# Another assignment of nodes to partitions in the first layer of a graph network

## The edit

In the first layer, partition p of tile a holds node 4p + a of the group, in all groups but the last one. So x, WX, the four tables and the new rows are moved with the four tiles of a partition in one run of 2048 B. The pair blocks are read with a stride of four nodes. The counts of turns and steps are loaded from on-chip memory with `value_load`, which carries its bounds.

```diff
             else:
                 v = t[g * GN:(g + 1) * GN, :] if isinstance(g, int) else t[bass.ds(g * GN, GN), :]
-            return v.rearrange("(a p) f -> p a f", a=A)
+            if isinstance(g, int) and g == NG - 1:
+                return v.rearrange("(a p) f -> p a f", a=A)
+            return v.rearrange("(p a) f -> p a f", a=A)
+
+        def tile_nodes(at, a):
+
+            return slice((NG - 1) * GN + a * P, (NG - 1) * GN + (a + 1) * P) if at.last else bass.DynSlice(at.g * GN + a, P, A)
...
-            return loaded(eng.engine, step_total[0:1, 0:1], 1, STEPS + NG, "the kernel writes one of two numbers",
-                          STEPS + TAIL_STEPS)[0]
+            return eng.value_load(step_total[0:1, 0:1], min_val=STEPS + TAIL_STEPS, max_val=STEPS + NG)
...
-            scattered = loaded(mybir.EngineType.SP, turns_by[0:1, 3:5], 2, TURNS * 16, "sixteen for each turn")
+            scattered = [sp.value_load(turns_by[0:1, i:i + 1], min_val=0, max_val=TURNS * 16) for i in (3, 4)]
...
-                                     PAIR_BLOCKS[h][bass.ds((at.g * A + a) * P, P), :, F_W0 * HALF:(F_W0 + 1) * HALF]
+                                     PAIR_BLOCKS[h][tile_nodes(at, a), :, F_W0 * HALF:(F_W0 + 1) * HALF]
...
-                halves = loaded(pe.engine, turns_by[0:1, 0:3], 3, TURNS // 2 + 1, "half of the turns each")
-                scattered = loaded(pe.engine, turns_by[0:1, 3:4], 1, TURNS * 16, "sixteen for each turn")[0]
+                halves = [pe.value_load(turns_by[0:1, i:i + 1], min_val=0, max_val=TURNS // 2 + 1) for i in range(3)]
+                scattered = pe.value_load(turns_by[0:1, 3:4], min_val=0, max_val=TURNS * 16)
```

## The computation

```python
def _L0_gnn_ref(node_features, edge_index, edge_values, W, b):
    row, col = (edge_index[0], edge_index[1])
    vals = jnp.where(row != col, edge_values, jnp.zeros_like(edge_values)) ** 2
    wx = node_features @ W.T + b
    messages = vals[:, None] * wx[col]
    temp = jax.ops.segment_sum(messages, row, num_segments=n_nodes)
    return wx * temp
...
x = _layernorm(x + _L0_gnn_ref(x, edge_index, edge_weight, L0_gnn_W, L0_gnn_b), axis=-1)
...
```

## Where the time went without the edit

| | |
|---|---|
| time, median of 3 runs | 12,613.94 us (12,610.46 to 12,633.85) |
| span of the profiled execution | 12,620.5 us |
| TensorE matmul busy | 9,549.9 us (76%) |
| GpSimd busy | 8,923.1 us (71%) |
| VectorE busy | 4,897.8 us (39%) |
| DMA share, 70 to 250 us | 0.88, 299 GB/s |
| DMA share, 3330 to 3770 us | 0.85, 185 GB/s |
| granted TensorE clock, 70 to 250 us | 0.55 |
| granted TensorE clock, 3330 to 3770 us | 0.82 |

### Its profile

The page is one execution under the profiler, slowest core; times in us unless marked ns, Lnnn a source line. Parts: engine busy times, 40 slices in busy tenths (PEclk is TensorE's granted clock), DMA queues, the critical chain, the costliest instruction groups (busy, mean ns, idle before and its releaser), DMA issues. The chain is left out here.

```text
span 12620.5 us, 166294 instructions
## 1 busy us (share of the span) xinstructions
PE 9549.9 (76%) x37162; PEld 5843.8 (46%) x37163; DVE 4897.8 (39%) x18947; ACT 1738.7 (14%) x4396; POOL 8923.1 (71%) x8364
## 2 busy tenths in 40 slices
PE   5777777788767777655555666589997999879997
PEld 3444444322465555534344444444444544445554
DVE  3333333455324333333334444433333333334443
ACT  1111111222221000000000111011110000012221
POOL 1888888877306777677776777677776777767776
PEclk6555555677788998777776877799998999989998
DMA  8999999899985555344444555488885888767775
GB/s 299 228 220 222 221 221 220 143 116 113 161 185 125 121 120 120 90 109 109 110 103 109 143 141 144 113 250 254 256 253 159 257 255 254 221 183 235 236 231 152
DMA packets 2877824, 2271.86 MB, mean 180 GB/s; under 512 B 1207763, under 2 KB 2650960, under 8 KB 2877494
## 3 DMA queue, kind: packets, MB, share of 16 engines
q1 hardware_dynamic: 2402300, 1630.55, 43.5%
q0 software_dynamic: 443536, 623.45, 25.9%
q10 hardware_dynamic: 31722, 15.04, 0.4%
HBM read 1536.88 MB, written 760.24 MB: 182 GB/s over the span
## 5 line engine op out<-in xcount | busy, mean ns | idle before, releaser
L1774 PE MATMUL bank<-work 128*128 128x512 f32 x4704 | 2139.9, 598 | 157.4 <-DMA work<-t_pairs 108.7
L1149 POOL DMA_INDIRECT ring<-t_types,stage x1692 | 1602.5, 947 | 661.4 <-issue 504.0
L1124 POOL DMA_INDIRECT t_sums<-ring,stage x1124 | 1743.7, 1551 | 438.3 <-issue 252.9
L2373 DVE TENSOR_TENSOR acc<-acc,bank 128x128 f32 x1686 | 481.9, 286 | 3826.3 <-PE bank L1794 3731.0
L1149 POOL DMA_INDIRECT ring<-t_x,stage x1128 | 1081.5, 959 | 922.3 <-ACT stage L1343 584.4
L1794 PE MATMUL bank<-ring 128*128 128x128 f32 x6768 | 1071.9, 308 | 637.7 <-DMA ring<-t_x,stage 307.4
L1794 PEld LDWEIGHTS bank<-ring 128*128 128x128 f32 x6768 | 966.5, 215 | 1009.1 <-issue 486.3
L1774 PEld LDWEIGHTS bank<-work 128*128 128x128 f32 x4704 | 853.6, 191 | 1032.6 <-issue 894.3
L2396 DVE TENSOR_SCALAR ring<-iota_f,meta_low 128x128 f32<-128x128 f32 x4496 | 1015.5, 306 | 1.8 <-DVE acc L2411 1.3
L1149 POOL DMA_INDIRECT more_rows<-t_types,stage x840 | 827.1, 985 | 255.9 <-issue 253.8
L1649 PE MATMUL bank<-aux 128*128 128x128 f32 x2248 | 528.0, 411 | 549.1 <-ACT aux L1275 548.8
(11 more groups left out here) (397 smaller groups left out, 14478.4 us busy)
## 6 DMA issues: line engine op xcount, KB each, us to landing
work<-t_pairs SPq DMA_DIRECT2D x588, 1024.0 KB, 6.0
t_pairs<-acc SPq DMA_DIRECT2D x560, 640.0 KB
work<-t_pairs SPq DMA_DIRECT2D x588, 256.0 KB, 4.0
t_types<-work SPq DMA_DIRECT2D x208, 512.0 KB, 7.4
work<-t_types SPq DMA_DIRECT2D x294, 256.0 KB
aux<-t_pairs SPq DMA_DIRECT2D x196, 256.0 KB, 4.9
work<-t_x SPq DMA_DIRECT2D x110, 256.0 KB
ring<-t_types,stage POOLq DMA_INDIRECT x1692
```

The costliest lines, as they stand in the source:

```text
L1124: pool.indirect_dma_start(TAB[k], bass.IndirectOffsetOnAxis(ap=stage[:, u:u + 1], axis=0), msg[:, u, :], None, compute_op=ALU.add).then_in ...
L1149: pool.indirect_dma_start(gathered[par][u], None, table, bass.IndirectOffsetOnAxis(ap=stage[:, par * U + u:par * U + u + 1], axis=0)).then ...
L1774: mm = pe.matmul(o, dense_t[:, tile, k_ * D:(k_ + 1) * D], dense_b[:, half, :, k_ * HALF:(k_ + 1) * HALF], start=first and k_ == 0, stop=e ...
L2373: v.tensor_tensor(into, into, bank[q][:, 0:P], ALU.add).then_inc(added, 1)
```

## On the chip

Faster: a run takes 0.55% less time than it did.

The changed kernel took 12,551.24 us (median of 4 runs, 12,543.71 to 12,558.50) against 12,616.51 us for the kernel before in the same comparison: a ratio of 0.9945 with a 95% interval of [0.9933, 0.9958]. The profiled executions span 12,556.8 and 12,620.5 us, 63.7 us apart. From line 566 of the old kernel on, the lines of the new one are 5 higher (old L1740 is new L1745).

The account below looks back on a forecast made before the run. The prediction took 512 B runs to slow two stretches, the WX pass (waiting for its stores) and the sums pass (looping through row loads): 12,614 - 33 - 35 = 12,546 us, range 12,500 to 12,592.

Parts of the forecast that it names:

- compute setting the pace: WX pass: with 2048 B runs a group's packets take 3.1 us, so compute of about 5 us a group sets the pace.
- The WX term: WX pass, about 70 to 245 us: lists some 26 us earlier, end of WX some 40; 33 us taken off.
- cap the gain: WX pass: the 25 MB attribute copy ahead on q1, whose bytes do not shrink, limits the gain; 33 us taken.
- The sums term: Sums pass: store and six row loads fall from 6.1 to 5.1 us; 1.4 us a group taken, 35 us over 25 groups.
- the guess: Sums pass: 512 B packets may cost more beside the pair reads, so 1.4 us a group was taken.
- What was expected to cost nothing: Sums pass pair reads keep 256 B pieces and only stride further apart; asserted count loads, once a pass, cost about 0.
- the forecast's way to a slower kernel: Sums pass: pair reads four rows apart land 2 us a tile later, 200 us added, near 12,750 us; slower 0.03.

## Looking back

### Why the prediction held, and where its terms were off

The forecast was 12,546 us (12,500 to 12,592), and 12,551 us was measured. It had two terms, 33 us from the WX pass and 35 us from the sums pass. The traces show 34 us and 22 us for them, and 8 us more in passes whose code did not change. So both stages gained by the mechanism forecast. The second term was too large by 13 us, one step of the first (compute setting the pace) failed, and that the total came within 5 us of the forecast is in part luck.

**The main cause.** The larger part of the gain, 33.8 us, is made in the first 250 us. The WX pass loads and stores through one DMA queue while the zeroing of the tables and the attribute copy fill the other with packets of 2 to 2.5 KB. The two queues take turns, so a 512 B packet had to wait for a large one: with only the count loads changed, one queue moved 4,438 small packets between 110 and 150 us while the other moved 4,747 large ones. With runs of 2048 B a group has a quarter of the packets. TensorE makes the last products for VectorE's lists only after the last WX group, and that group came at 205.4 us instead of 239.3 us. So the first scatter came at 246.8 us instead of 280.6 us. With the long runs in the WX pass alone the kernel gained 0.29% [0.18%, 0.41%]. That small packets are not slow by themselves here was shown by shortening the rival instead: with the attribute copy in 512 B runs, a WX group of 512 B runs took 4.7 us instead of 9.1 us.

**The WX term, 33 us.** The forecast multiplied 64 packets an engine by 129 ns, the mean times of one packet of either queue from 70 to 250 us added up (27 + 102 ns), and got 8.3 us a group. That averaged over three phases of the kernel before. Worked out for each phase alone, the same step comes near what was measured:

| us | beside the WX queue | ns a packet, others + WX | 64 turns, us | measured us a group |
|---|---|---|---|---|
| 84 to 104 | zeroing, 2048 B runs | 80 + 26 | 6.8 | 6.7 |
| 112 to 169 | attribute copy, 2560 B runs | 118 + 28 | 9.3 | 9.5 |
| 169 to 204 | the copy, and GpSimd's gathers for the lists on a third queue (1,280 packets of 3.3 KB) | 117 + 155 + 27 | 19.1 | 14.3 and 21.1 |

From 208 us on, the copy had ended and the last groups took as little as 2.6 us. In the changed kernel the forecast let compute of about 5 us a group set the pace. That held only up to about 95 us; from 98 to 205 us a group took 5.6 us, and ScalarE still waited 80.5 us for its stores. The shifts were forecast as 26 us at the first product for the lists and 40 us at the end of the pass, and came out as 33 and 34 us. The forecast's 33 us lay between its two values, one too small and one too large, so that it came so near is luck too.

The forecast also said that the attribute copy on the sync engine's queue would cap the gain, and this was half right. The next store on that queue now takes 10.3 us instead of 4.9 us before the loads behind it are issued, and the first node load is only 24.7 us early. But those loads had slack: TensorE's first product of the slot pass moved by 33.8 us (265.1 to 231.3 us). The cap was reached where the WX pass ended still earlier, at 193.5 us, with the long runs in the WX pass alone: there TensorE waited 8.13 us for that queue.

**The sums term, 35 us.** The mechanism was right: the period runs through the store and six row loads, which stand in the queue ahead of the pair tile that the next group needs. Issuing the pair loads first, with all runs short as before, took the pass from 497.6 to 377.3 us. The size was wrong. Packet prices taken from the WX window gave 1.0 us a group; the forecast raised this to 1.4 us on the guess that 512 B packets cost more beside the pair reads. The pass shrank by 22.0 us over 24 periods, 0.9 us each, so the guess was the failed step. With the new order in the sums pass alone it was 476.3 us against 497.6 us. The period was also read from one pair of turns as 21.9 us; the mean over the pass is 497.4 / 24 = 20.7 us.

**What was expected to cost nothing.** Reading the pair blocks four nodes apart was the forecast's way to a slower kernel (200 us). It cost under 1 us: 476.3 us with the stride, 475.5 us without. The count loads with `value_load` alone gave a ratio of 1.0003 [0.9990, 1.0015].

**What remains open.** The traces put 34 + 22 = 56 us on the two passes, and the profiled executions differ by 63.7 us. The rest lies in passes whose code did not change: 4.5 us in the pass over the frequent destinations and 3.8 us behind the last table product. Over the eight traces these two stretches range from 911.6 to 937.2 us and from 8,788.3 to 8,818.6 us, so the rest is within their scatter; a small effect of the change on them is neither shown nor excluded.

### What to carry to other kernels

Where two DMA queues are busy together, compare the packet sizes of both. In this kernel the one with the small packets got the small share, and lengthening its runs, or shortening the rival's, changed its speed without changing the bytes. In one queue, look first at the order. Making the runs of the rows that stand ahead of an urgent load four times longer gained 0.9 us a group here, and putting the urgent load first gained 5.0 us. A DMA share of 0.85 did not mean that the stage was bound by its transfers; look for what the first wait of each period stands behind. Price a packet in each phase by itself, as a mean over phases hides which one is slow.

### What the runs showed of the hardware

The DMA share was no measure of what is left. The sums pass ran at a share of 0.85 and 185 GB/s from 3330 to 3770 us before; with another order of issue it ran at 250 GB/s, and the queue's packets added up to 118.7% of 16 engines' time. So records of packets on one engine overlap, and the record of one took 24 to 25 ns in both (0.845 x 16 x 440 us / 249,969 = 23.8 ns before, 1.187 x 16 x 310 us / 235,691 = 25.0 ns with the new order).

In the sums pass a wait of TensorE also costs what follows it. In the kernel before, the eight turns that followed a wait of 7.42 us took 1.97 us, and the eight of the next tile 1.04 us. With the pair loads first, a wait of 2.61 us was followed by 1.81 us, and the granted clock of the stretch was 0.94 instead of 0.82.

The pass over the frequent destinations, with the same code everywhere, took 924.6, 920.1, 930.8, 925.8, 917.3, 911.6, 915.3 and 937.2 us in the eight traces, while the slot pass stayed between 2,086.6 and 2,090.0 us. A difference of 10 us in the total of two single runs therefore says nothing, and a gain of 20 us is read better from stage boundaries than from two totals.
